# Linear-attention layer: the values of two chunks weighed in one go, attention rows kept twice, the last output projection placed inside the third feed-forward layer

## The edit

`attn` and `num_v` become two buffers, one for even and one for odd chunks. PE weighs chunks 0 and 1 together, and chunks 2 and 3 together (`weigh_pair`), each pair one `hidden2` block later than its first chunk was weighed before; `scores` of chunks 1 and 3 now stand alone. `project_out` of chunk 1 goes between two parts of the third of these blocks, and that of chunk 3 between the halves of the first `ffn_out`. DVE's order follows: `divide` in pairs, `norm1` in pairs, and `norm1`, `normalise1` and `low_x1` of chunk 2 now all between the last `low` and the first `norm2`. ACT takes `high_x1` one block later. The first sequence's attention keeps its order.

```diff
@@ -127,7 +127,7 @@
         kv_sb = sb("kv_sb", [P, C - 1, G, P])
         den = sb("den", [P, G, T])
         few = sb("few", [P, G, C, P // DH])
-        attn = sb("attn", [P, G, P])
+        attn = sb("attn", [P, 2, G, P])
         st1 = sb("st1", [P, 7])
         mv1 = sb("mv1", [P, C, 2])
         rs1 = sb("rs1", [P, C, 2])
@@ -162,7 +162,7 @@
         open_rden = ffn_ps[1][:, 0:G * P].rearrange("p (g t) -> p g t", g=G)
         open_kv = ffn_ps[0][:, 0:KV * 2 * DH].rearrange("p (c g e) -> p c g e", c=C - 1, g=G)
         kv_v = att_ps[1][:, 0:KV * 2 * DH].rearrange("p (c g e) -> p c g e", c=C - 1, g=G)
-        num_v = att_ps[1][:, 0:G * P].rearrange("p (g t) -> p g t", g=G)
+        num_v = [att_ps[1][:, i * G * P:(i + 1) * G * P].rearrange("p (g t) -> p g t", g=G) for i in range(2)]
         wk_in = [sem("wk_in0"), sem("wk_in1")]
@@ -460,40 +460,47 @@
                                            start=(c == 0 and g == 0), stop=True, skip_group_check=True)
                 mm.then_inc(kv_full.sem, 1)
-            def weigh(b, c):
+            def weigh_pair(b, c):
+                pe.wait_ge(kv_ready.sem, kv_ready.at(b, 1))
                 if c == 0:
-                    pe.wait_ge(kv_ready.sem, kv_ready.at(b, 1))
                     pe.wait_ge(v_ready.sem, v_ready.at(b, C))
+                    weigh_state(1, True)
                 else:
                     pe.wait_ge(attn_ready.sem, attn_ready.at(b, c))
-                    weigh_state(c)
-                pe.wait_ge(s_done.sem, s_done.at(b, 2 * (c + 1)))
+                    weigh_state(c, True)
+                    weigh_state(c + 1, False)
+                pe.wait_ge(s_done.sem, s_done.at(b, 2 * (c + 2)))
+                for i in range(2):
+                    for g in range(G):
+                        mm = weigh_group(c + i, g, False)
+                    mm.then_inc(num_full.sem, 1)
+            def weigh_state(c, first):
                 for g in range(G):
-                    mm = weigh_group(c, g)
-                mm.then_inc(num_full.sem, 1)
-            def weigh_state(c):
-                for g in range(G):
-                    pe.matmul(num_v[:, g, :], kv_sb[:, c - 1, g, :], qf[:, g, c * P:(c + 1) * P],
-                              start=(g == 0), stop=False, skip_group_check=True)
-            def weigh_group(c, g):
+                    pe.matmul(num_v[c % 2][:, g, :], kv_sb[:, c - 1, g, :], qf[:, g, c * P:(c + 1) * P],
+                              start=(g == 0 and first), stop=False, skip_group_check=True)
+            def weigh_group(c, g, first):
                 for par in range(2):
                     for a in range(PAIRS):
-                        mm = pe.matmul(num_v[2 * DH * a:2 * DH * (a + 1), g, :],
+                        mm = pe.matmul(num_v[c % 2][2 * DH * a:2 * DH * (a + 1), g, :],
                                        vpad[:, c, g * PAIRS + a, par * 2 * DH:(par + 1) * 2 * DH],
                                        s_sb[:, c % 2, a, g, par, :],
-                                       start=(c == 0 and g == 0 and par == 0), stop=(par == 1),
+                                       start=(first and g == 0 and par == 0), stop=(par == 1),
                                        skip_group_check=True)
                 return mm
+            def scores_taken(b, c):
+                pe.wait_ge(s_done.sem, s_done.at(b, 2 * (c + 1)))
             def project_out(b, c):
                 ps = att_bank(b, 6 + c)
                 pe.wait_ge(attn_ready.sem, attn_ready.at(b, c + 1))
                 for g in range(G):
-                    mm = pe.matmul(ps[:, 0:D], attn[:, g, :], wo[:, g, :],
+                    mm = pe.matmul(ps[:, 0:D], attn[:, c % 2, g, :], wo[:, g, :],
                                    start=(g == 0), stop=(g == G - 1))
                 mm.then_inc(att_full.sem, 1)
@@ -626,9 +633,9 @@
                     pe.wait_ge(attn_ready.sem, attn_ready.at(0, c))
                     pe.wait_ge(open_masked, 2 + c)
                     pe.wait_ge(open_cut, c)
-                    weigh_state(c)
+                    weigh_state(c, True)
                 for g in range(G):
-                    mm = weigh_group(c, g)
+                    mm = weigh_group(c, g, c == 0)
                 mm.then_inc(num_full.sem, 1)
             def step(b, f):
@@ -668,15 +675,27 @@
                 hidden2(f, 3)
                 for c in range(C):
                     fill(f, c, 0)
+                    if att and c == 2:
+                        project_out(b, 1)
+                    if att and c % 2 == 0:
+                        scores_taken(b, c)
                     fill(f, c, 1)
-                    if att:
-                        weigh(b, c)
+                    if att and c % 2 == 0:
+                        scores(c + 1).then_inc(s_full.sem, 1)
+                    elif att:
+                        weigh_pair(b, c - 1)
                         if c < C - 1:
                             scores(c + 1).then_inc(s_full.sem, 1)
                     fill(f, c, 2)
-                    if att:
-                        project_out(b, c)
-                for c in range(C):
+                    if att and c % 2 == 1:
+                        project_out(b, c - 1)
+                if att:
+                    ffn_out(f, 0, 0, FT // 2)
+                    project_out(b, C - 1)
+                    ffn_out(f, 0, FT // 2)
+                else:
+                    ffn_out(f, 0)
+                for c in range(1, C):
                     ffn_out(f, c)
             opening()
@@ -882,10 +901,11 @@
                 high(f, 1, 2)
                 high(f, 1, 3)
                 for c in range(C):
-                    if att and c > 0:
-                        high_x1(b, c - 1)
+                    if att and c > 1:
+                        high_x1(b, c - 2)
                     high(f, 1, 4 + c)
                 if att:
+                    high_x1(b, C - 2)
                     high_x1(b, C - 1)
                 if att:
                     for c in range(C):
@@ -958,8 +978,10 @@
             def divide(b, c):
                 dve.wait_ge(rden_ready.sem, rden_ready.at(b, c + 1))
-                dve.wait_ge(num_full.sem, num_full.at(b, c + 1))
-                dve.tensor_tensor(attn[:], num_v, den[:, :, c * P:(c + 1) * P], ALU.mult).then_inc(attn_ready.sem, 1)
+                dve.wait_ge(num_full.sem, num_full.at(b, 2 * (c // 2 + 1)))
+                if c > 1:
+                    dve.wait_ge(att_full.sem, att_full.at(b, 5 + c))
+                dve.tensor_tensor(attn[:, c % 2, :, :], num_v[c % 2], den[:, :, c * P:(c + 1) * P], ALU.mult).then_inc(attn_ready.sem, 1)
             def keep_states(b, ps=kv_v):
@@ -1122,22 +1144,36 @@
                     mask_scores(b, 0, 1)
                     invert(b, 2)
                 low(f, 1, 3)
-                for c in range(C):
-                    if att:
-                        divide(b, c)
-                        if c < C - 1:
-                            mask_scores(b, c + 1, 0)
-                        if c > 0:
-                            normalise1(b, c - 1)
-                        if c < C - 1:
-                            mask_scores(b, c + 1, 1)
-                        if c > 0:
-                            low_x1(b, c - 1)
-                        else:
-                            invert(b, 3)
-                    low(f, 1, 4 + c)
-                    if att:
-                        norm1(b, c)
+                if att:
+                    mask_scores(b, 1, 0)
+                    mask_scores(b, 1, 1)
+                    invert(b, 3)
+                low(f, 1, 4)
+                if att:
+                    divide(b, 0)
+                    divide(b, 1)
+                    mask_scores(b, 2, 0)
+                    mask_scores(b, 2, 1)
+                low(f, 1, 5)
+                if att:
+                    norm1(b, 0)
+                    norm1(b, 1)
+                    normalise1(b, 0)
+                    low_x1(b, 0)
+                    normalise1(b, 1)
+                    mask_scores(b, 3, 0)
+                    mask_scores(b, 3, 1)
+                low(f, 1, 6)
+                if att:
+                    low_x1(b, 1)
+                    divide(b, 2)
+                    divide(b, 3)
+                low(f, 1, 7)
+                if att:
+                    norm1(b, 2)
+                    norm1(b, 3)
+                    normalise1(b, 2)
+                    low_x1(b, 2)
                 norm2(f, 0)
                 if att:
                     normalise1(b, C - 1)
```

## The computation

```python
def phi(x): return softplus(x) + 1e-6
qf, kf, v = phi(heads(x @ Wq.T)), phi(heads(x @ Wk.T)), heads(x @ Wv.T)
def step(carry, inp):                    # over the 512 tokens
    kv, z = carry; qt, kt, vt = inp
    kv = kv + einsum('bhd,bhe->bhde', kt, vt)
    z = z + kt
    num = einsum('bhd,bhde->bhe', qt, kv)
    den = einsum('bhd,bhd->bh', qt, z) + 1e-6
    return (kv, z), num / den[..., None]
x = layernorm(x + merge(out) @ Wo.T)
h = concatenate([x, -x])                 # 512 features
h = relu(s0 * (h @ pm1(k0))) * 2         # 1024
h = relu(s1 * (h @ pm1(k1))) * 2         # 1024
x = layernorm(x + s2 * (h @ pm1(k2)))    # 256
```

## Baseline

| | |
|---|---|
| median time | 1092.25 us |
| lowest time | 1090.89 us |
| profiled execution | 1090.21 us, span 1088.4 us |
| PE busy | 1076.2 us (99%) |
| DVE busy | 766.6 us (70%) |
| ACT busy | 453.4 us (42%) |
| POOL busy | 202.8 us (19%) |
| chain that ended last | PE 95%, DVE 2%, DMA 1% |
| mean granted clock | 0.997 |

### Profiler output for the unedited kernel

The page is one execution under the profiler, slowest core; times in us unless marked ns, Lnnn a source line. Parts: engine busy times, 40 slices in busy tenths (PEclk is TensorE's granted clock), DMA queues, the critical chain, the costliest instruction groups (busy, mean ns, idle before and its releaser), DMA issues.

```text
span 1088.4 us, 25234 instructions
## 1 busy us (share of the span) xinstructions
PE 1076.2 (99%) x9778; PEld 648.2 (60%) x9778; DVE 766.6 (70%) x1342; ACT 453.4 (42%) x807; POOL 202.8 (19%) x450
## 2 busy tenths in 40 slices
PE   8899999999999999999999999999999999999998
PEld 5556556565565655656566565655656556565654
DVE  5867678586776767767676775867858677676753
ACT  3751815417153271623617145171541715327131
POOL 2311302122030210302103021120212203021011
PEclk8999999999999999999999999999999999999999
DMA  7111202112021220212103022120211202120010
GB/s 237 41 54 36 77 14 55 41 43 68 14 58 39 53 58 23 54 39 53 53 24 87 5 53 53 34 77 14 58 39 43 67 14 58 39 58 14 10 30 20
DMA packets 90656, 51.88 MB, mean 48 GB/s; under 512 B 63120, under 2 KB 81808, under 8 KB 90640
## 3 DMA queue, kind: packets, MB, share of 16 engines
q1 hardware_dynamic: 89104, 49.70, 16.7%
q0 software_dynamic: 528, 1.05, 0.3%
q10 hardware_dynamic: 1008, 0.92, 0.3%
HBM read 28.45 MB, written 8.39 MB: 34 GB/s over the span
## 4 chain that ended last, share of the span: by engine, by line
PE 95%; DVE 2%; DMA 1%; issue 0%; POOL 0%; ACT 0%; ACTq 0%; POOLq 0%; DVEq 0%
PE ffn_ps L523 41%; PE ffn_ps L537 10%; PE att_ps L485 6%; PE s_ps L507 5%; PE ffn_ps L507 5%; PE att_ps L382 5%; PE att_ps L496 5%; PE s_ps L369 5%; PE att_ps L360 4%; PE s_ps L412 4%; PE att_ps L479 2%; PE s_ps L418 1%; PE att_ps L457 1%; PE att_ps L440 1%; PE att_ps L441 1%
## 5 line engine op out<-in xcount | busy, mean ns | idle before, releaser
L523 PE MATMUL ffn_ps<-h,w 128*128 128x512 f16 x2048 | 467.6, 379 | 0.0
L523 PEld LDWEIGHTS ffn_ps<-h,w 128*128 128x128 f16 x2048 | 193.0, 98 | 230.4 <-issue 14.8
L1007 DVE SCALAR_TENSOR_TENSOR h<-ffn_ps,h 128x512 f16<-128x512 f32 x190 | 125.9, 676 | 131.5 <-ACT h L771 131.5
L771 ACT ACTIVATE h<-ffn_ps 128x512 f16<-128x512 f32 x190 | 108.7, 589 | 222.7 <-PE ffn_ps L523 222.7
L753 ACT ACTIVATE x1p<-x,c 128x256 f16<-128x256 f32 x64 | 32.5, 508 | 304.9 <-DVE x L992 304.9
L950 DVE TENSOR_TENSOR s_sb<-s_ps,causal 128x1024 f32<-128x1024 f32 x120 | 143.8, 1219 | 17.5 <-PE s_ps L418 17.5
L1205 POOL TENSOR_TENSOR rs<-mv,consts 128x1 f32<-128x1 f32 x64 | 12.7, 199 | 620.8 <-DVE mv L978 620.8
L537 PE MATMUL ffn_ps<-w,h 128*128 128x256 f16 x1024 | 114.5, 273 | 0.0
L956 DVE RECIPROCAL den<-den 128x256 f32<-128x256 f32 x60 | 104.7, 1745 | 7.0 <-ACT den L743 7.0
L537 PEld LDWEIGHTS ffn_ps<-w,h 128*128 128x128 f16 x1024 | 99.7, 98 | 14.2 <-DVE h L1007 0.2
L962 DVE TENSOR_TENSOR attn<-att_ps,den 128x256 f32<-128x256 f32 x60 | 25.5, 425 | 70.6 <-PE att_ps L485 70.6
(11 more groups left out here) (115 smaller groups left out, 1345.6 us busy)
## 6 DMA issues: line engine op xcount, KB each, us to landing
xw_sb<-x_w_dram SPq DMA_DIRECT2D x16, 512.0 KB, 4.6
x_sb<-x_dram SPq DMA_DIRECT2D x64, 128.0 KB, 2.0
out_dram<-y SPq DMA_DIRECT2D x64, 128.0 KB, 1.7
xt_sb<-x_t_dram SPq DMA_DIRECT2D x30, 256.0 KB, 2.9
h<-k_dram SPq DMA_DIRECT2D x1, 1024.0 KB, 10.7
h<-k_dram POOLq DMA_DIRECT2D x1, 1024.0 KB, 8.4
x1t<-x1p SPq DMA_TRANSPOSE x64, 2.6
xt_sb<-x_t_dram ACTq DMA_DIRECT2D x2, 256.0 KB, 3.5
```

The lines of the kernel that those rows point to most:

```text
L523: mm = pe.matmul(ps[:], w1[:, d, m * P:(m + 1) * P], h1[:, h, d, :], start=(d == 0 and h == 0), stop=(d == FT - 1 and h == 1))
L771: act.activation(to[:, 0, m, :], of, ACT.Relu).then_inc(high_ready.sem, 1)
L1007: dve.scalar_tensor_tensor(out=to[:, 1, m, :], in0=of, scalar=0.0, in1=to[:, 0, m, :], op0=ALU.max, op1=ALU.subtract).then_inc(low_ready.s ...
```

## On the chip

The kernel now needs 2.8% more time.

The changed kernel takes 1120.3 us (median of 4 runs), against 1091.57 us for the kernel before in the same comparison: a ratio of 1.0277, 95% interval 1.0262 to 1.0291. One of the four executions of the kernel before took 1589.2 us, for a reason that nothing here shows; the ratio is taken without it, and the median of the other three is 1090.89 us. The changed kernel is slower by 2.8%, as forecast (1118 us, range 1098 to 1130).

The account below looks back on a forecast made before the run. PE was taken to bound the kernel, with 66.42 us of work in a 66.42 us step. Waits of 2.0 us less 0.3 saved, 1.7 us a step, made 26 us over 15 steps: 1118 us, range 1098 to 1130.

Parts of the forecast that it names:

- The wait of the third layer's chunk 2 for norm2 of chunk 0: Third layer: PE waits 0.65 us per step, as DVE's norm2 of chunk 0 frees the bank only at 6.0 us.
- The wait of chunk 3 for norm2 of chunk 1: Third layer: norm2 of chunk 0 and chunk 3's 1.4 us precede norm2 of chunk 1; PE waits another 0.8 us.
- The projection of chunk 3, behind norm1 of chunk 2: Output projection of chunk 3 on PE: waits 0.15 us per step for DVE's norm1 of chunk 2.
- The projection of chunk 1, behind norm1 of chunk 0, two masks and a low half: Before the third layer: PE waits about 0.4 us for norm1, behind two 1.2 us masks and a low half on DVE.
- Fewer switches of shape: Weighing matmuls on PE: pairing removes two switches of shape per step and should save some 0.3 us.
- The sum: Whole step: 2.0 us of waits less 0.3 saved, 1.7 us; by 15 steps, 26 us, giving 1118 us.
- The way to the other side: DVE clears banks just in time; only fewer switches count, perhaps 0.5 us a step: 1085 us; no own chance stated.

## Looking back

### Why the prediction was right

The forecast was 1118 us, slower; measured were 1120.3 us against 1091.57, a ratio of 1.0277 (without the execution of 1589.2 us). The mechanism held too, term by term; two of its five terms were too small.

**The main cause is DVE's new order, which clears PSUM banks too late for PE.** PE was busy for all of the 66.42 us of a step; no spare time on it could take up a wait. `norm1` takes an output projection from its bank, `norm2` takes a chunk of the third layer from its bank, and `normalise1` and `low_x1` make the rows for the next feed-forward net and free no bank. The change moved `norm1`, `normalise1` and `low_x1` of chunk 2 from ahead of the last low half to behind it, so they stand between it and the `norm2` that frees the bank of the third layer's chunk 0. With `norm2` of chunk 0 put back ahead of `normalise1` and `low_x1`, `norm2` of chunk 1 ahead of both `low_x1`, and all else of the change kept, a step fell from 68.46 to 67.01 us and the kernel from 1120.3 to 1102.0 us. With `norm1` of chunk 0 moved ahead of a low half instead, alone, a step fell to 67.88 us and the kernel to 1112.4 us. With both of these moves, and `norm1` of chunk 2 ahead of a low half too, a step took 66.14 us and the kernel 1089.5 us, where the kernel before took 1090.4: the whole loss had gone, with the pairs, the two copies of `attn` and PE's new order still there. The other way round, the kernel before with `normalise1` and `low_x1` of chunk 3 moved ahead of `norm2` of chunk 0, and no other edit, took 1114.3 us, 1.54 us a step more; 0.93 us of DVE's idle time in its step was a wait for POOL that the changed kernel does not have, so this run shows the mechanism and not the size.

Point by point, per step:

- *The wait of the third layer's chunk 2 for norm2 of chunk 0*, forecast at 0.65 us: 0.63 measured (3.25 us for 24 matmuls that take 2.62).
- *The wait of chunk 3 for norm2 of chunk 1*, forecast at 0.8: 0.81 measured (2.56 us for 16 matmuls that take 1.75). These two, 1.44 us, are the 1.45 that `norm2` put back ahead gave back.
- *The projection of chunk 3, behind norm1 of chunk 2*, forecast at 0.15: 0.29 measured, by the rounded starts 0.18 for the later start and 0.10 for its four matmuls, which take 0.97 us from start to start instead of 0.87. Twice the forecast. It stayed in the kernels that left `norm1` of chunk 2 where the change has it, and went in the one that moved it.
- *The projection of chunk 1, behind norm1 of chunk 0, two masks and a low half*, forecast at 0.4: the stretch was 0.58 us longer, and moving this norm1 ahead gave back 0.58. Of it, 0.48 us is the later start (435.52, where six matmuls of 1.30 us end at 435.04) and 0.10 the four matmuls behind the gap, again 0.97 instead of 0.87. The forecast gave no working for its 0.4, so whether it counted the list too short or left out the slower restart stays open. The idle time that the trace prints, 0.32 us, is no measure of the cost, as the row ahead is drawn to the modelled end of overlapping matmuls.
- *Fewer switches of shape*, forecast at 0.3 saved: 0.28 saved, seen in the kernel whose DVE order left no wait. One group of 64 weighing matmuls took 1.89 us where two of 32 took 2.02. The Trainium skill, "TensorEngine Tiling (Array Packing)", Key Properties, says that a change of tiling mode drains TensorE; the trace fits that, with 0.13 us for each pair of groups joined, and shows the time rather than the draining. The two pairs make 0.26 of the 0.28; other rows of the step shift by up to 0.09 us and nearly cancel.
- *The sum*, forecast at 1.7 us a step and 26 us: 2.04 a step, 30.6 in 15 steps, 31.4 in the span of the profiled executions. What was short was the two projections, by 0.3 us together.
- *The way to the other side*, that DVE clears the banks just in time and only the switches count, perhaps 0.5 us a step and 1085 us: it did not happen in the changed kernel. In the kernel with all three of DVE's moves it did happen in the steps, at 0.28 us (14 step lengths, all 66.14 us), and even there the total stayed at 1089.5 us. `low_x1` comes later in that order, and at the end, where no query and key projections stand between the third layer and the next first layer, PE waited 2.5 us for its rows and ran the first layer's start slowly: 3.8 us once, against 4.2 saved.

The Trainium skill, "Perfetto Trace Analysis", Optimization Strategy, says that the same gap repeating on the engine that should be saturated can mean too little SBUF or PSUM. The trace has such a gap (30 waits in 15 steps, 0.47 and 0.64 us each), and the resource named by it is indeed a PSUM bank. But the gap went with the same banks, by the order of the engine that empties them (1120.3 to 1102.0 us): of the two readings, too few buffers and buffers emptied late, the second was enough here. No run tried more banks.

### What to carry to other kernels

When one engine is busy for the whole step, look at each bank or buffer that it waits for, and count on the emptying engine's own list what stands ahead of the instruction that frees it, waits for third engines included; here a pair of 1.4 us ahead of a 0.5 us instruction cost 1.44 us a step, where the merged groups save 0.28. When the producer is regrouped, the emptying engine need not be regrouped in the same manner: order its list by the times at which each bank is wanted. After such a repair, look at the first and last steps by themselves, as the work that hides a late transfer in the middle is missing there (3.8 us once, here).

### What the runs showed of the hardware

A gap of 2.6 us on PE went together with a lower granted clock afterwards. The kernel that keeps the change and moves `norm2` and the two `norm1` ahead on DVE (1089.5 us) shows it once, between the last third layer with attention beside it and the first layer behind it. Stretches of that place (us; then PE, PEld, DVE, ACT and POOL busy; then PE's clock, DMA share, GB/s):

```profile
1037.70:1040.30 2.60, 0.07 (x1) 0.03 (x1) 1.27 (x6) 1.12 (x3) 2.05 (x8) 0.93 0.57 128
1040.30:1043.53 3.23, 3.23 (x9) 1.14 (x10) 0.69 (x1) 1.15 (x2) 0.00 (x0) 0.52 0.39 135
1043.53:1046.98 3.45, 3.45 (x18) 1.56 (x16) 2.11 (x4) 2.39 (x4) 0.00 (x0) 1.00 0.02 5
```

PE stood idle for nearly all of the first stretch; in the second the clock was 0.52, close to the lower of the two levels, 1.2 GHz, and eight matmuls took 3.23 us; at full clock (2.4 GHz) eight of the same took 1.72 us in the kernel before. So behind the gap 1.5 us more were lost. The kernel that moves `norm2` alone has the same gap at the same place (2.7 us), and the two stretches behind it ran at 0.66 and 0.81, with 1.7 us lost. Shorter gaps did nothing of the kind: the changed kernel has waits of 0.3 to 0.6 us in every step, and the kernel before with `norm2` of chunk 0 late one of 1.4 us, and steps of both ran at a mean of 1.00.
